# Half of the V projection moved into the attention passes, and rotation tables made on the chip

### Which function is being tuned?

```python
# x: (2, 8192, 1024); 16 heads of 64
def attn(x):
    qkv = (x @ w_qkv).reshape(B, L, 3, H, D).transpose(2, 0, 3, 1, 4)
    q, k, v = rope(qkv[0]), rope(qkv[1]), qkv[2]
    a = softmax(einsum('bhqd,bhkd->bhqk', q, k) * D ** -0.5)
    return einsum('bhqk,bhkd->bhqd', a, v).transpose(0, 2, 1, 3).reshape(B, L, C) @ w_proj + b_proj
x = x + attn(layernorm(x))
x = x + ffn(layernorm(x))   # per sequence: 2 of 8 low-rank experts, gated by the first row
```

### Which lines change?

V of head pairs 0 to 3 stays in the prologue. V of head pairs 4 to 7 is projected in the first four passes, as a third side block of each slot, taken out of PSUM by VectorE and stored by one transfer of 128 rows x 4 heads pairs x 260 bytes. The side blocks of a slot are spread evenly over its steps. In the prologue the cos and sin tables of a group are no longer loaded: GpSimd makes them from the tables of the first 512 angles and the cos and sin of the group's first angle, with six operations a group. The first half of V's weights is loaded after the first row tiles, the second half late in the prologue; the loads of later V rows and of the projection's weights move accordingly.

```diff
+VPASS = 4
+def third(h, s):
+    if s < 4:
+        return ("Q", h + 1, s), 8
+    if s < 8:
+        return ("NQ", h + 1, s - 4), 1
+    if s < 12:
+        more = (8, 1, 0, 0)[s - 8] if h + 1 < HP else 0
+        return ("C1", h, s - 8), 16 + more
+    return ("C2", h, s - 12), 16
+
+def side_blocks():
...
+        for g in range(NG):
+            o = SLOT * g
+            if nx and g:
+                at(o, h, ("NK", h + 1, g - 1), 0, 1)
+            todo = [(("K", h + 1, g), 8)] if nx else []
+            if h < VPASS:
+                todo.append((("V", h, g), 8))
+            if nx or g >= 8:
+                todo.append(third(h, g))
+            whole = max(14, sum(n * cost.get(name[0], 1.0)
+                                for name, n in todo))
+            spent = 0.0
+            for name, n in todo:
+                runs = {}
+                for m in range(n):
+                    j = o + 1 + int((SLOT - 1) * spent / whole)
+                    lo, _ = runs.get(j, (m, m))
+                    runs[j] = lo, m + 1
+                    spent += cost.get(name[0], 1.0)
...
 # SyncE
+            def v_store_late(m):
+                h, s = divmod(m, NG)
+                kt = 4 * s + h
+                e.wait_ge(pr_free, BLK["V", h, s] + 1)
+                e.dma_start(
+                    out=vscr[4:8, :, kt * VW:(kt + 1) * VW].rearrange(
+                        "h p x -> p h x"),
+                    in_=vst2[m % 2].rearrange("p (h x) -> p h x", h=4)
+                    ).then_inc(d_v2[m % 2], 16)
...
+            e.dma_start(out=cs0_s[:], in_=cs0).then_inc(d_cs0, 16)
             x_load(0)
...
-            cs_load(0)
             x_load(1)
             for g in range(NG):
-                if g + 1 < NG:
-                    cs_load(g + 1)
                 if g + 2 < NG:
                     x_load(g + 2)
...
 # GpSimd
-            for fc in range(2):
-                e.dma_start(out=wv_s[:, fc * 4096:(fc + 1) * 4096], ...
+            def angles(g):
+                c0, s0 = cs0_s[:, 0:512], cs0_s[:, 512:1024]
...
+                if g >= 2:
+                    e.wait_ge(rope, rope_no(0, "Q" if g < NQC + 2 else "K", g - 2) + 1)
+                if g:
+                    e.wait_ge(turn_sin, g)
+                e.tensor_scalar(out=cs_t[:], in0=s0, scalar1=sb, ..., op0=ALU.mult)
+                e.tensor_scalar(out=cosb[g % 2][:], in0=c0, scalar1=cb, ..., op0=ALU.mult)
+                e.wait_ge(turn_part, 4 * g + 2)
+                e.tensor_tensor(out=cosb[g % 2][:], in0=cosb[g % 2][:],
+                                in1=cs_t[:], op=ALU.subtract).then_inc(turn_cos, 1)
...                 # and the same three for sinb, with c0 * sb + s0 * cb
+            e.wait_ge(d_cs0, 16)
+            angles(0)
+            angles(1)
+            e.wait_ge(d_x[3], 16)
+            e.dma_start(out=wv_s[:, 0:4096], in_=wv[:, 0:4096]).then_inc(d_wv, 16)
...
                 rotate(0, "K", g)
                 if g < NQC:
                     rotate(0, "Q", g)
+                if g + 2 < NG:
+                    angles(g + 2)
...
+                if g == 13:
+                    e.dma_start(out=wv1, in_=wv[:, 4096:8192]).then_inc(d_wv1, 16)
 # TensorE
             def values(g, tl):
-                for fc in range(2):
...                 # one block of 8 matmuls for a tile, not two
+                elif kind == "V":
+                    for m in range(lo, hi):
+                        o = m * 512 + h * 128
+                        i = e.matmul(p[:], xg_of(h + 1, name[2])[:, o:o + 128],
+                                     wv1[:, m * 512:(m + 1) * 512],
+                                     start=(m == 0), stop=(m == CH - 1))
 # VectorE
+            def values_take(h, s):
+                m = NG * h + s
+                p = written("V", h, s)
+                wait_pos(e, d_v2[m % 2], 16 * (m // 2))
+                e.tensor_copy(vst2[m % 2]..., p...).then_inc(pr_free, 1)
```

More of the change, by code:

```diff
@@ L29, with at @@
 XR = 12
[L32 to L39, removed]
+VPASS = 4
[9 more added lines that the diff above has]
+def side_blocks():
+    b, steps = {}, [[] for _ in range(NIT)]
+    cost = {"C1": 0.28, "C2": 0.2}
     def put(*name):
         b[name] = len(b)
+    def at(j, h, name, lo, hi):
+        put(*name) if lo == 0 else None
+        steps[STEPS * h + j].append((name, lo, hi))
     put("cls")
@@ L59, in block_numbers @@
         nx = h + 1 < HP
[L60 to L74, removed]
+        for g in range(NG):
[17 more added lines that the diff above has]
+                    spent += cost.get(name[0], 1.0)
+                for j in sorted(runs):
+                    at(j, h, name, *runs[j])
         if nx:
-            put("NK", h + 1, NG - 1)
-            put("BC", h + 1)
-        put("C3", h)
+            at(241, h, ("NK", h + 1, NG - 1), 0, 1)
+            at(245, h, ("BC", h + 1), 0, 2)
+        at(248, h, ("C3", h), 0, 1)
     for i in range(6):
         put("G", i)
-    return b
-BLK = block_numbers()
+    return b, steps
+BLK, SIDE = side_blocks()
+SIZE = {name: hi for step in SIDE for name, _, hi in step}
+DONE = [[name for name, _, hi in step if hi == SIZE[name]] for step in SIDE]
 def rope_no(hp, kind, s):
@@ L162, in build_fused @@
             "shuf", "t2_done", "rope", "sq_done"))
+        d_cs0, turn_part, turn_cos, turn_sin = (sem(n) for n in (
+            "d_cs0", "turn_part", "turn_cos", "turn_sin"))
         bnd_in, bnd_max, bnd_ln, mb_done = (sem(n) for n in (
@@ L211, in build_fused @@
         cls_s = T("cls_s", [128, CH], F32)
+        cs0_s = T("cs0_s", [128, 1024 + 2 * NG], F32)
+        cs_t = T("cs_t", [128, 512], F32)
+        vst2 = [T(f"vst2{i}", [128, 4 * VW], BF16) for i in range(2)]
         with contextlib.ExitStack() as px:
@@ L235, in build_fused @@
         wv_s, vst = Kb[1], Vb[1]
+        wv1 = wp_s[:, 0:4096]
         with contextlib.ExitStack() as p2:
@@ L308, in group_used @@
             if hp == 0:
-                e.wait_ge(v_mm, 8 * (s + 1))
-            else:
-                e.wait_ge(pr_done, BLK["Q" if s < NQC else "K", hp, s] + 1)
+                e.wait_ge(v_mm, 4 * (s + 1))
+                return
+            e.wait_ge(pr_done, max(BLK["Q" if s < NQC else "K", hp, s],
+                                   BLK.get(("V", hp - 1, s), 0)) + 1)
         blk = top.enter_context(nc.Block())
@@ L339, in v_store @@
             def v_store(g):
[L340 removed]
+                e.wait_ge(vev, 4 * (g + 1))
                 e.dma_start(
[L342 removed]
+                    out=vscr[0:4, :, g * 520:(g + 1) * 520].rearrange(
                         "h p x -> p h x"),
[L344 to L345 removed]
+                    in_=vst[:, (g % 2) * 2080:(g % 2) * 2080 + 2080].rearrange(
+                        "p (h x) -> p h x", h=4)).then_inc(d_vo[g % 2], 16)
+            def v_store_late(m):
[7 more added lines that the diff above has]
+                    ).then_inc(d_v2[m % 2], 16)
             def vb_load(hp, j):
                 for i in range(2):
[L350 removed]
+                    if hp < 4:
+                        e.wait_ge(d_vo[i], 16 * (2 * j + 2))
+                    elif hp == 4:
+                        e.wait_ge(d_v2[i], 16 * (24 + 2 * j + 2))
+                    else:
+                        e.wait_ge(d_v2[i], 16 * 32)
                 e.dma_start(out=Vb[hp % 2][:, j * 2080:(j + 1) * 2080],
@@ L381, in sync_program @@
                 cs_load(n)
-                if s == 2:
+                m = n - NG - 3
+                if 0 <= m < VPASS * NG:
+                    v_store_late(m)
+                if s == 6:
                     if hp == 1:
@@ L386, in sync_program @@
                     else:
-                        e.wait_ge(o_done, STEPS * (hp - 1))
+                        e.wait_ge(o_done, STEPS * (hp - 1) + KT)
                         e.wait_ge(pr_done, BLK["C2", hp - 2, 3] + 1)
-                    for j in range(4):
-                        vb_load(hp, j)
+                    if hp != VPASS:
+                        for j in range(4):
+                            vb_load(hp, j)
+                m -= 1
+                if m // NG == VPASS - 1 and m % 4 == 3:
+                    vb_load(VPASS, m % NG // 4)
             for tt in range(NT):
@@ L404, in gpsimd_program @@
             e.memset(ones2[:], 1.0).then_inc(consts, 1)
-            e.memset(vst.rearrange("p (k x) -> p k x", x=65)[:, :, 64:65],
-                     1.0).then_inc(consts, 1)
-            for fc in range(2):
-                e.dma_start(out=wv_s[:, fc * 4096:(fc + 1) * 4096],
-                            in_=wv[:, fc * 4096:(fc + 1) * 4096]
-                            ).then_inc(d_wv, 16)
+            for t in (vst[:, 0:4160], vst2[0][:], vst2[1][:]):
+                e.memset(t.rearrange("p (k x) -> p k x", x=65)[:, :, 64:65],
+                         1.0).then_inc(consts, 1)
@@ new lines, in angles @@
+            def angles(g):
+                c0, s0 = cs0_s[:, 0:512], cs0_s[:, 512:1024]
```

(180 more changed lines are left out.)

51 lines of the change are left out of this document (15 added, 36 removed).

### What does the profiler show before the change?

How to read it: one execution, slowest core, us unless ns; L and a number is a source line. 1 busy time by engine, 2 the same in 40 slices (tenths; PEclk the granted TensorE clock), 3 DMA queues, 4 the chain that set the end, 5 groups by cost and what they waited for, 6 DMA issues and landing times.

```text
span 2601.5 us, 66454 instructions; the slowest of 8 cores (2593.8 to 2601.5 us)
## 1 busy us (share of the span) xinstructions
PE 2312.9 (89%) x25425; PEld 1176.1 (45%) x25425; DVE 700.8 (27%) x1534; ACT 2267.4 (87%) x2390; POOL 486.9 (19%) x392
## 2 busy tenths in 40 slices
PE   3999979899989998999899989998999898778887
PEld 2444434444444444444444444444444444444443
DVE  4676512221221222112211221122212210000465
ACT  2444469999999999999999999999999999999632
POOL 1211112111211121122112211221112111000242
PEclk9999989999999999999999999899999999999999
DMA  7899853234323332333233333332323222000132
GB/s 201 255 253 273 233 168 123 99 112 134 122 99 108 105 124 99 111 103 123 99 117 97 122 99 119 95 122 99 113 93 123 99 83 66 2 2 2 42 114 81
DMA packets 93288, 301.17 MB, mean 116 GB/s; under 512 B 9131, under 2 KB 25645, under 8 KB 75958
## 3 DMA queue, kind: packets, MB, share of 16 engines
q1 hardware_dynamic: 88662, 277.54, 33.2%
q0 software_dynamic: 4320, 19.40, 3.4%
HBM read 265.18 MB, written 42.21 MB: 118 GB/s over the span
## 4 chain that ended last, share of the span: by engine, by line
PE 45%; ACT 41%; issue 9%; DVE 3%; DMA 2%; ACTq 1%; SPq 0%; POOL 0%; DVEq 0%; POOLq 0%
ACT PT L1305 40%; PE O L639 11%; PE S L619 11%; PE VP L550 9%; PE PR L504 6%; PE PR L658 1%; PE MO L807 1%; PE PTX L540 1%; DMA x<-xb 1%; PE PP L771 1%; PE PR L513 1%; ACTq L303 1%; PE MO L795 1%; DVE bnb L882 1%; DVE PT L1127 1%
## 5 line engine op out<-in xcount | busy, mean ns | idle before, releaser
L1305 ACT ACTIVATE PT<-S,Mb 128x1024 bf16<-128x1024 f32 x2048 | 2066.9, 1228 | 20.4 <-PE S L622 20.1
L619 PE MATMUL S<-Qb,Kb 64*128 64x512 bf16 x2048 | 775.2, 379 | 205.7 <-ACT PT L1305 158.6
L639 PE MATMUL O<-Vb,PT 128*128 128x65 bf16 x16384 | 862.3, 196 | 2.6 <-DVE oqm L1022 1.8
L639 PEld LDWEIGHTS O<-Vb,PT 128*128 128x128 bf16 x16384 | 618.0, 98 | 468.8 <-issue 468.8
L622 PE MATMUL S<-Qb,Kb 64*128 64x512 bf16 x2048 | 801.2, 391 | 0.0
L417 POOL TENSOR_TENSOR t<-sh,sin 128x512 f32<-128x512 f32 x160 | 204.3, 1277 | 1619.5 <-DVE sh L914 1619.4
L619 PEld LDWEIGHTS S<-Qb,Kb 64*128 64x128 bf16 x2048 | 189.6, 93 | 628.0 <-issue 622.8
L504 PE MATMUL PR<-xg,wkq 128*128 128x512 bf16 x1280 | 458.9, 384 | 14.0 <-DMA xg<-xscr 12.8
L914 DVE LOAD_MASK_SELECT sh<-PR x160 | 2.2, 14 | 909.3 <-PE PR L504 909.3
L550 PE MATMUL VP<-Kb,xg 128*128 128x512 bf16 x1024 | 231.6, 379 | 0.0
L1256 ACT CAST Vb<-VP 128x512 bf16<-128x512 f32 x128 | 75.9, 593 | 155.3 <-PE VP L550 155.3
(11 more groups left out here) (125 smaller groups left out, 1012.1 us busy)
## 6 DMA issues: line engine op xcount, KB each, us to landing
xg<-xscr SPq DMA_DIRECT2D x112, 1024.0 KB, 7.6
x<-xb SPq DMA_DIRECT2D x64, 512.0 KB, 9.0
cos<-cosK SPq DMA_DIRECT2D x128, 256.0 KB, 2.8
sin<-sinK SPq DMA_DIRECT2D x128, 256.0 KB, 3.3
vscr<-Vb SPq DMA_DIRECT2D x16, 1040.0 KB, 11.0
Vb<-vscr SPq DMA_DIRECT2D x32, 520.0 KB, 7.8
xscr<-xg SPq DMA_DIRECT2D x16, 1024.0 KB, 8.8
xres<-xb POOLq DMA_DIRECT2D x16, 512.0 KB, 3.8
```

The costliest lines, as they stand in the source:

```text
L619: e.matmul(s[:, 0:512], k[0:64, kt * 128:(kt + 1) * 128], q[0:64, qc * 512:(qc + 1) * 512], start=True, stop=True, tile_position=(0, 0))
L639: i = e.matmul(OA[ab][:, j * 65:(j + 1) * 65], PT[J % 4][:, ab * 512 + j * 128: ab * 512 + (j + 1) * 128], Vb[h % 2][:, kt * VW + ab * 65: ...
L1305: e.activation(out=PT[J % 4][:], in_=S[J % 2][:], func=AF.Exp, bias=Mb[h % 2][:, qc:qc + 1], scale=LAM).then_inc(exp_done, 1)
```

### How fast was the old version?

| | |
|---|---|
| median of 3 runs | 2601.82 us (2600.17 to 2667.91) |
| the profiled execution: its own time, its span | 2603.34 us, 2601.5 us |
| cores' spans | 2593.8 to 2601.5 us |
| TensorE matmul, ScalarE, VectorE, GpSimd busy | 89%, 87%, 27%, 19% of the span |
| exponentials (L1305) | 2048, first at 341.1 us, last at 2433.4 us; 2066.9 us busy, 20.4 us idle before them |
| V projection (L550) | 1024 matmuls of 512 columns |
| GpSimd's rotation (L417, L422) | 1277 and 1284 ns for one operation of 128 x 512 |
| VectorE's part of a group | statistics 8 x 678 ns, normalising 4 x 1.0 us, take 736 + 674 ns |

### What was expected?

TensorE was taken to bind the prologue and ScalarE the passes: 2602 us, less 70 for the prologue and 4 for the start, plus 10 for the passes, gives 2538 us, between 2508 and 2580.

### Faster or slower?

The edit cost 3.0% of the run time.

The changed kernel takes 2678.81 us, median of four runs (2677.39 to 2710.81). The ratio to the kernel before is 1.0297, 95% interval 1.0267 to 1.0327: 3% slower. The profiled execution took 2678.84 us, its span 2677.3 us (core 1).

The account below looks back on a forecast made before the run.

Parts of the forecast that it names:

- the sum of the passes: Passes: slots with K, V and Q together take 15.6 us against 15.15; with the starts of the passes, 10 us added.
- other slots fit: Passes: only the four slots with K, V and Q together exceed ScalarE's 15.15 us; the others add nothing.
- the starts of the passes: Passes: slower starts, put together with the slots' 7 us, bring the added time to 10 us.
- the 7 forecast for the columns: Passes: TensorE's added matmuls cost 0.45 us in each of 16 slots, 7 us.
- The prediction's other side: Groups held near 17.5 us by GpSimd's chain and DMA, 0.1 us per two-projection step: about 2615 us; 0.04 for slower.
- V's half: Prologue: half of V's projection leaves TensorE, 110 us of its work, which leaves 177 us there.
- four engines between 177 and 200 us: Prologue: TensorE 177, GpSimd about 177, VectorE 180, DMA 200 us; chained by two buffers each, they take 218, 70 less.
- the start would gain 4 more: Start of the prologue: loading the weights later lets the first tiles begin some 4 us sooner.
- Six operations were counted at 1.28 us: Prologue, GpSimd: six table operations a group, 16 x 7.7 = 123 us beside its 54, so about 177.
- The rate at a full DMA share: Prologue: DMA engines move about 270 GB/s at full share; some 54 MB stay, 200 us by estimate.

### Why was the prediction wrong?

**The main cause** is the order of VectorE's program, not V in the passes. The change, beyond what the excerpt of its diff shows, also put VectorE's square of the K block behind the slot's last takes:

```diff
-                    if u == 14 and s + 1 < NG:
-                        square(h + 1, "K", s)
...
+                for name in DONE[J]:       # takes of the blocks that end at this step
...
+                if nx and u == 14 and s + 1 < NG:
+                    square(h + 1, "K", s)
```

In the trace VectorE works in the order of its program: it stood idle for 5.71 us while the square's K block lay ready, because a take stood ahead of it. In a slot with a Q block the take of Q waits for TensorE's last Q matmul, at the slot's last step; the square now stands behind it; and TensorE's first side block of the next slot, the norm, waits for the square. The scores behind the norm in TensorE's program come late with it, and ScalarE, which sets the pace of the passes, runs dry: on the slowest cores its idle time in the passes was 20 us before, 105 after, and 27 with the square ahead. TensorE's wait for squares, 1.1 us before, was 79.0. With the square ahead again and nothing else moved, the changed kernel took 2589.1 us, not 2678.8, and its passes were 90.2 us shorter. With the late square alone, the kernel before took 2680.0 us, not 2605.0. The order explains the whole loss; without it the change gains 0.6% (ratio 0.9939, 0.9915 to 0.9962).

**The step that failed** is the sum of the passes. It took the slots that hold K, V and Q together for the only ones that grow: "14 x 0.90 + 10 x 0.216 + 0.9 = 15.6 us against 15.15", and "other slots fit". It adds up TensorE's work and takes for granted that each side block finds its input ready. No term stands for who feeds a side block, and the moved square was not followed. The prediction gave 10 us for the passes; they grew by 113.6, 90.2 of them by the order. (The sum itself is 15.66, which would have made 8 us of its 7, beside 3 for the starts of the passes.)

**A stall cost more than its wait.** TensorE waited 79 us for squares, and moving the square gave back 90.2. In the kernel before, with the square late alone, it waited 66 us and the passes grew by 76.7. In one case, looked at closely, 2.12 us of waiting were followed by two steps at half clock; the granted clock by stretch, kernel after:

```profile
1460.00:1467.00 7.00, 6.78 (x80) 3.16 (x78) 1.28 (x4) 7.00 (x8) 2.53 (x2) 1.00 0.01 4
1467.00:1470.00 3.00, 0.89 (x11) 0.38 (x9) 2.51 (x3) 1.66 (x2) 1.83 (x2) 0.97 0.00 0
1470.00:1473.00 3.00, 3.00 (x24) 1.22 (x23) 0.68 (x1) 1.33 (x2) 0.69 (x1) 0.50 0.36 94
```

The clock is the third number from the end: 2.4 GHz, and 1.2 GHz (0.50) after the wait. The steps from 1470.08 to 1472.02 and to 1473.41 took 1.94 and 1.39 us; the same work takes 1.11 and 0.90 at full clock (0.90 is a measured step with one projection, 1.11 one more matmul of 0.216). That is 1.3 us on top of a wait of 2.1. Over all passes of this core the granted clock was 0.97, and 0.99 with the square ahead; how much of the difference between 79 and 90 us the clock makes was not worked out.

**V in the passes: the right kind, the wrong size.** Said was 10 us, for four slots a pass with 24 matmuls. With the square ahead the passes were 23.4 us longer than before. Leaving out seven of each block's eight matmuls gave back 8.7, close to the 7 forecast for the columns; that is partly luck, for the second to fourth stretches of 15 steps in the passes with V were 0.6 to 1.0 us longer (medians of the cores), not 0.45, and with one matmul of eight still 0.3 to 0.6. The other 14.7 us stay with what was not in the sum: the copy, the store or the turns of the banks, which of them is open. (The even spread cost at most 0.5 us in each of passes five to seven, which have no V.) The prediction's other side, 2615 us, came nearer: it had groups near 17.5 us in the prologue, and they were 16.8 to 17.4; and it had 0.1 us for each of some 260 steps with two projections, 26 us, beside the 23.4 measured. That second agreement is luck in part, since only 8.7 us went with the matmuls; and it had no term for the square either.

**The prologue: 42 us shorter, not 74.** Said was that V's half would leave four engines between 177 and 200 us, that together they would need 218, 70 less than before, and that the start would gain 4 more. By the second take of a K block the changed kernel was already 10.4 us ahead (59.0 against 69.4 us, slowest cores), so the groups behind it gave some 30 us, not 70. Two things were mis-sized in them.

First, GpSimd's tables. Six operations were counted at 1.28 us, like its products of two tables. Those with one factor are slower: 1.56 us at 12.44 us, while VectorE stood idle, and 1.6 to 1.8 in the mean later, with VectorE busy for three quarters of the time. And they slow VectorE. Kernel after, 60 to 290 us (mean ns of one, behind the comma):

```profile
L971 DVE TENSOR_SCALAR PT<-x,mvb,rstd 128x1024 bf16<-128x1024 f32 x56 | 61.9, 1108 | 0.3 <-issue 0.3
...
L469 POOL TENSOR_SCALAR cs_t<-cs_s 128x512 f32<-128x512 f32 x13 | 23.5, 1804 | 3.0 <-POOL Kb L507 2.3 <-POOL Qb L507 0.7
```

Normalising took 1108 ns in the mean, not 1001 as before. With the tables of the first two groups alone made, and used for all groups, it took 1008. (The longest, 1.6 us, are there in all three kernels.) TensorE's longest waits for it in the middle of the prologue (118 to 254 us) were 1.9 us, and 1.7 with two tables; the granted clock there was 0.90 to 0.92, and 1.00 with two tables. Where it fell, a block of eight V matmuls took 3.1 us to the next block's start (190.40 to 193.52) and not 1.73. With the tables of two groups only, the prologue was 14.2 us shorter (283.6 against 297.8). With the tables loaded it was 9.5 us shorter than with GpSimd's: making them on the chip cost more than the loads it saved, although the DMA engines were full with the loads.

Second, the ring between the engines. From one take of a K block to the next (the starts of VectorE's shuffles) a group without Q took 17.8 us before, 16.8 to 17.4 in the changed kernel for most groups, and 14.7 to 15.6 with the two tables only; the forecast (218 of 288 us) meant 13.5. A group's K projection waits for its transposes, these for VectorE's normalising, and VectorE's take for the K projection: even with no tables to make or load VectorE then stood 2.6 us in each group (28.5 us in 11), while it waited for no row of x. That this ring keeps the groups at 15 us is read from these waits; no run took the ring away, and the DMA engines, at a share of 0.93 to 1.04 there, are ruled out only in so far as no engine is seen to wait for them.

The start gained more than the 4 us forecast: the first take came at 36.6 us, not 49.1. Then the first V block stood 7.8 us for its weights (first line: busy us, mean ns | idle time before, and what ended it). Here too something that could have gone early stood behind something slow: GpSimd issues this load behind the twelve operations for the tables of two groups, at 32.42 us (second line), though the rows of x for which it waits had landed by 19.2. With the tables loaded and not made it issued it at 16.93 us (third line), and no V matmul waited for weights.

```profile
L640 PE MATMUL VP<-Kb,xg 128*128 128x512 bf16 x512 | 134.7, 411 | 7.8 <-DMA Kb<-wv 7.8
...
32.42 0.61 POOL L491 DMA_DIRECT2D Kb<-wv  x1
...
16.93 0.53 POOL L490 DMA_DIRECT2D Kb<-wv  x1 [14.02 <-DMA x<-xb]
```

**What was right.** V's half came off TensorE as counted (512 matmuls in the prologue, not 1024). The rate at a full DMA share, put at 270 GB/s, was 276 to 282 with the tables loaded, though only 255 in the kernel with two tables. And the passes without the late square stay ScalarE's, with 27 us of idle time in 2117 on the slowest core.

### What carries over to other kernels?

Where a diff rewrites the program of an engine that works in order, follow every operation whose result another engine waits for, and ask what now stands ahead of it: an input that is ready early must not queue behind one that comes late. A sum of work per slot can't show this; the wait rows of the trace after did at once (1.1 us before, 79 us after). When a busy engine is relieved, look next at the round trip between the engines, not only at the next fullest one.

### What did the runs show of the hardware?

- TensorE's clock fell to 1.2 GHz after an idle time of only 2.12 us inside a dense loop, and the step that started 3.8 us after the wait's end (1473.41 us) ran at 2.4 GHz again. The length of the wait does not settle it: in the prologue of the changed kernel waits of 1.92 us were followed by a granted clock of 1.00 (139 to 142 us) and of 0.51 (189.7 to 193 us). What told the two apart was not looked for.

```profile
139.14 0.61 PE L631 MATMUL PTX<-idn_s,PT 128*128 128x128 bf16 x8 [1.92 <-DVE PT L971]
139.58 1.89 PE L640 MATMUL VP<-Kb,xg 128*128 128x512 bf16 x8
...
189.68 0.94 PE L631 MATMUL PTX<-idn_s,PT 128*128 128x128 bf16 x8 [1.92 <-DVE PT L971]
190.40 3.28 PE L640 MATMUL VP<-Kb,xg 128*128 128x512 bf16 x8
```

- VectorE's square of 128 x 512 (both inputs from SBUF) took 1.32 us beside a GpSimd product, 0.42 alone; it ended 0.28 us after GpSimd's operation did (1469.50 and 1469.22). In the mean over all passes the square of K took 641 ns in the changed kernel and 424 before. The Trainium skill, "SBUF — State Buffer", section "SBUF: two separate sides", says that VectorE and GpSimd share one pair of SBUF ports, and that an operation of VectorE with two SBUF inputs and one of GpSimd that reads SBUF shut each other out for a whole instruction. The trace agrees: the square did not end before GpSimd's product had.
- GpSimd's products of a 128 x 512 table with one factor per row took 1.61 to 1.80 us in the mean in the prologue (60 to 290 us), and 1.56 while VectorE was idle. Its operations on two tables took 1.26 to 1.58 us in the same stretch, and 1.27 in the passes.
